# Weighting the last group's expert results at their copy out of PSUM, and adding them to rows in DRAM by the transfers

**Profiler page.** One profiled execution on the slowest core, in us unless ns is written; L12 is line 12 of the kernel. 1 busy time (PEld: TensorE's weight loads), 2 busy tenths in 40 slices (PEclk: granted clock), 3 DMA queues, 4 the chain that ended last, 5 costly groups with the idle time before them and its releaser, 6 DMA issues.

```text
span 895.5 us, 17654 instructions
## 1 busy us (share of the span) xinstructions
PE 775.3 (87%) x5706; PEld 675.6 (75%) x5707; DVE 507.6 (57%) x1552; ACT 337.6 (38%) x757; POOL 401.1 (45%) x407
## 2 busy tenths in 40 slices
PE   6999997999998799869998774989997999899990
PEld 3676765886888799757798773568987999799990
DVE  5556758745655644365554656696566563734443
ACT  1424524452435433234565342255635323122211
POOL 3002130105336455366555762443458466566652
PEclk9999999999999999989999987999999999999995
DMA  9000011003224545743234445203455676987745
GB/s 309 3 1 1 1 48 60 12 11 104 78 78 125 153 146 137 246 138 89 83 115 142 144 126 147 72 15 119 140 174 163 186 227 189 293 265 233 235 148 146
DMA packets 89838, 114.23 MB, mean 128 GB/s; under 512 B 10913, under 2 KB 64033, under 8 KB 89377
## 3 DMA queue, kind: packets, MB, share of 16 engines
q1 hardware_dynamic: 79776, 92.77, 33.8%
q0 software_dynamic: 9984, 20.47, 8.2%
HBM read 96.68 MB, written 16.52 MB: 126 GB/s over the span
## 4 chain that ended last, share of the span: by engine, by line
PE 65%; DVE 15%; DMA 5%; POOL 5%; ACT 4%; issue 4%; SPq 1%; DVEq 0%; POOLq 0%; ACTq 0%
PE PS L826 19%; PE PS L818 9%; PE PS L951 6%; PE PS L925 5%; PE PS L938 3%; PE PS L966 3%; PE PS L896 3%; PE PS L1006 3%; PE PS L891 3%; DMA tile_x<-rows,token_at 2%; POOL home L682 2%; PE PS L1015 2%; PE PS L811 1%; DVE con_sb L1700 1%; DVE X L1879 1%
## 5 line engine op out<-in xcount | busy, mean ns | idle before, releaser
L826 PE MATMUL PS<-tile_xT,weights_mem 128*128 128x128 f32 x2184 | 290.2, 279 | 17.8 <-ACT tile_xT L1278 7.3
L826 PEld LDWEIGHTS PS<-tile_xT,weights_mem 128*128 128x128 f32 x2184 | 271.1, 194 | 27.6 <-issue 14.5
L682 POOL DMA_INDIRECT home<-tile_y,home_at x156 | 155.6, 998 | 223.4 <-ACT tile_y L1278 176.8
L664 POOL DMA_INDIRECT tile_x<-rows,token_at x156 | 153.4, 983 | 120.9 <-DVE home_at L1713 54.6
L818 PE MATMUL PS<-expert_mem,hidT 128*128 x1092 | 151.5, 279 | 2.9 <-DVE hidT L1536 0.9
L1536 DVE TENSOR_TENSOR hidT<-act_g,PS 128x512 f32<-128x512 f32 (+1 forms) x140 | 87.2, 623 | 107.9 <-PE PS L826 85.1
L1289 ACT ACTIVATE act_g<-PS 128x512 f32<-128x512 f32 (+1 forms) x140 | 76.8, 549 | 169.9 <-PE PS L826 169.2
L818 PEld LDWEIGHTS PS<-expert_mem,hidT 128*128 128x128 f32 x1092 | 136.2, 194 | 6.0 <-issue 5.3
L1278 ACT ACTIVATE tile_y<-PS 128x128 f32<-128x128 f32 x117 | 32.5, 277 | 107.9 <-PE PS L818 107.6
L1278 ACT ACTIVATE attention_mem<-PS 128x512 f32<-128x512 f32 (+4 forms) x62 | 37.2, 608 | 79.6 <-PE PS L938 47.5
L951 PEld LDWEIGHTS PS<-attention_mem 128*128 128x128 f32 x512 | 60.3, 192 | 5.3 <-issue 3.3
(11 more groups left out here) (269 smaller groups left out, 1061.2 us busy)
## 6 DMA issues: line engine op xcount, KB each, us to landing
weights_mem<-in_wg SPq DMA_DIRECT2D x78, 256.0 KB, 3.3
weights_mem<-in_wu SPq DMA_DIRECT2D x78, 256.0 KB, 3.8
weights_mem<-in_wg SPq DMA_DIRECT2D x78, 176.0 KB, 2.4
weights_mem<-in_wu SPq DMA_DIRECT2D x78, 176.0 KB, 2.6
rows<-routed SPq DMA_DIRECT2D x4, 1024.0 KB, 5.5
normedT<-home SPq DMA_DIRECT2D x16, 256.0 KB, 4.7
routed<-home SPq DMA_DIRECT2D x16, 256.0 KB, 5.6
tile_x<-rows,token_at POOLq DMA_INDIRECT x156
```

The costliest lines, as they stand in the source:

```text
L664: pool.indirect_dma_start(tile_x[:, t % X_BUFS, :], None, rows[l][g], bass.IndirectOffsetOnAxis(ap=token_at[:, n % 2, t:t + 1], axis=0)).t ...
L682: pool.indirect_dma_start(home[l][g], bass.IndirectOffsetOnAxis(ap=home_at[:, n % 2, t:t + 1], axis=0), tile_y[:, t % Y_BUFS, :], None).th ...
L826: mm = nc.tensor.matmul(bank(tile_banks(alone, c % 2)[m], j * P, (j + 1) * P), weights_mem[:, c % W_BUFS, m, j * P:(j + 1) * P], tile_xT[: ...
```

**Old kernel.**

| | us |
|---|---|
| median of 3 runs | 897.72 (897.27 to 898.45) |
| profiled execution | 897.41 |
| its span | 895.5 |
| TensorE matmul busy | 775.3 (87%) |
| VectorE busy | 507.6 (57%) |
| GpSimd busy | 401.1 (45%) |
| ScalarE busy | 337.6 (38%) |
| GpSimd, scatters L682, x156 | 155.6, 998 ns each |
| GpSimd, gathers L664, x156 | 153.4, 983 ns each |

**Task.**

```python
x = hidden_states.reshape(-1, H)              # 4096 x 128
logits = x @ gate_w.T                         # 8 experts
routing_weights, selected = phi_routing(logits)   # two choices per token
wte = jnp.zeros((T, E), x.dtype).at[jnp.arange(T)[:, None], selected].add(routing_weights)
out = jnp.zeros_like(x)
for e in range(E):
    h = jax.nn.silu(x @ w1[e].T) * (x @ w3[e].T)      # 512 wide
    out = out + wte[:, e:e + 1] * (h @ w2[e].T)
# and outside: x = x + out
```

**Patch.** Only the last group (layer 1, group 1) is treated in a new way. A DRAM tensor `sums` is filled with the group's rows of `X`. The weights of the group's choices are stored in DRAM, and GpSimd loads each tile's 128 weights, one per slot, by an indirect transfer with 4 bytes per row. VectorE multiplies by them while it copies the result out of PSUM. GpSimd's transfer then adds the rows to `sums`, at the token's row; empty slots go to 128 unused rows. Because both choices of a token add to one row, a transfer is issued only when the one before has landed. The read-back, the weighting and the sums at the end are gone, and one transfer copies `sums` to the output. The weights are computed one tile earlier, and VectorE's loop over tiles is written out.

```diff
+        "unused_row": GTOK + 1 + p[:, None],
...
+    sums = nc.dram_tensor("sums", (GTOK + P, DIM), F32, kind="Internal").ap()
+    choice_weights = nc.dram_tensor("choice_weights", (P * 2 * GT, 1), F32, kind="Internal").ap()
...
+        def summed(l, g):
+
+            return (l, g) == (1, 1)
...
-            copy(tile_y[:, o, :], bank(tile_banks(alone, t % 2)[3], DIM, 2 * DIM)).then_inc(down_done, 1)
...
+            result = bank(tile_banks(alone, t % 2)[3], DIM, 2 * DIM)
+            if summed(l, g):
+                engine.wait_ge(slot_loaded[o], 16 * (t // X_BUFS + 1))
+                nc.vector.tensor_scalar(tile_y[:, o, :], result, slot_weight[:, t:t + 1], None, ALU.mult).then_inc(down_done, 1)
+            else:
+                copy(tile_y[:, o, :], result).then_inc(down_done, 1)
...
                     store_rows(l, g)
+                    if summed(l, g):
+                        sp.wait_ge(y_added, GROUPS)
+                        sp.dma_start(sums[0:GTOK, :].rearrange("(i p) d -> p i d", p=P), X[:, g * GT:(g + 1) * GT, :]).then_inc(sums_begun, 16)
+                        sp.dma_start(sums[GTOK:GTOK + P, :], X[:, g * GT, :]).then_inc(sums_begun, 16)
...
             for s in range(-1, EXPERT_TILES):
+                if s == 0:
+                    sp.wait_ge(last_weights, 1)
+                    sp.dma_start(choice_weights.rearrange("(p n) o -> p (n o)", p=P), weight[:, 1].rearrange("p k i -> p (k i)")).then_inc(weights_stored, 16)
...
-            results(1, 1)
-            stored(1)
-            sp.wait_ge(out_stored, 16 * GROUPS * (GT // HOME_TILES))
+            for u in range(Y_BUFS):
+                sp.wait_ge(tile_sent[u], 16 * buffer_before(1, 2, u))
+            sp.dma_start(out[GB:BATCH].rearrange("b (q r) d -> (b q) (r d)", q=P // GB), sums[0:GTOK, :].rearrange("(q r) d -> q (r d)", q=P)
+                         ).then_inc(out_stored, 16)
+            sp.wait_ge(out_stored, 16 * (GT // HOME_TILES + 1))
...
+            def slot(t):
+
+                pool.indirect_dma_start(slot_weight[:, t:t + 1], None, choice_weights,
+                                        bass.IndirectOffsetOnAxis(ap=weight_row[:, t:t + 1], axis=0)).then_inc(slot_loaded[t % X_BUFS], 16)
...
+                if s == -1 and summed(l, g):
+                    pool.wait_ge(weights_stored, 16)
+                    for t in range(X_BUFS):
+                        slot(t)
+                if s >= 1 and summed(l, g):
+                    t = s - 1
+                    pool.wait_ge(down_done, before + t + 1)
+                    if t == 0:
+                        pool.wait_ge(sums_begun, 32)
+                    else:
+                        o = (t - 1) % Y_BUFS
+                        pool.wait_ge(tile_sent[o], 16 * (buffer_before(l, g, o) + (t - 1) // Y_BUFS + 1))
+                    pool.indirect_dma_start(sums, bass.IndirectOffsetOnAxis(ap=home_at[:, n % 2, t:t + 1], axis=0),
+                                            tile_y[:, t % Y_BUFS, :], None, compute_op=ALU.add).then_inc(tile_sent[t % Y_BUFS], 16)
+                    if t + X_BUFS < EXPERT_TILES:
+                        slot(t + X_BUFS)
+                elif s >= 1:
-                if s >= 1:
...
-            combine([(1, 1, c) for c in range(GT // HOME_TILES)])
...
-            weigh(1, 1, range(GT // HOME_TILES))
...
-                if c == 0:
+                if c == -1:
                     weights1(1)
...
-            experts_alone(dve, step, 1, 1, tiles, last_but_one)
-            combine(1, 1, range(GT // HOME_TILES))
+            experts_alone(dve, step, 1, 1, tiles, last_but_one, loops=0)
```

More of the change, by code:

```diff
@@ L361, in two_layers @@
         number_at, empty, later = (sb(n, [P, EXPERT_TILES]) for n in ("number_at", "empty", "later"))
+        weight_from, weight_row = sb("weight_from", [P, EXPERT_TILES]), sb("weight_row", [P, EXPERT_TILES], I32)
+        slot_weight = sb("slot_weight", [P, EXPERT_TILES])
         expert_of = sb("expert_of", [1, 2 * GROUPS * EXPERT_TILES], I32)
@@ L446, in two_layers @@
         out_stored = sem("out_stored")
+        sums_begun, last_weights, weights_stored = sem("sums_begun"), sem("last_weights"), sem("weights_stored")
+        slot_loaded = [sem(f"slot_loaded{u}") for u in range(X_BUFS)]
         def at(buf, i):
@@ L513, in result_copy, with experts_alone @@
             at_least(engine, tile_sent[o], 16 * (buffer_before(l, g, o) + i + t // Y_BUFS))
-            copy(tile_y[:, o, :], bank(tile_banks(alone, t % 2)[3], DIM, 2 * DIM)).then_inc(down_done, 1)
-        def experts_alone(engine, step, l, g, others, between=nothing):
+            result = bank(tile_banks(alone, t % 2)[3], DIM, 2 * DIM)
[4 more added lines that the diff above has]
+                copy(tile_y[:, o, :], result).then_inc(down_done, 1)
+        def experts_alone(engine, step, l, g, others, between=nothing, loops=LOOPS):
             for c in range(-1, LOOP_FROM):
@@ L521, in experts_alone @@
                 between(c)
[L522 to L525, removed]
+            if loops:
+                with engine.Fori(0, loops) as i:
+                    for c in range(LOOP_FROM, LOOP_FROM + X_BUFS):
+                        step(l, g, c, i, alone=True)
+            for c in range(LOOP_FROM + X_BUFS * loops, EXPERT_TILES + 1):
                 step(l, g, c, alone=True)
@@ L1651, in weights1 @@
                 wait()
-                on(vec.reciprocal(weight[:, g], denom[:]))
+                if g == 0:
+                    on(vec.reciprocal(weight[:, g], denom[:]))
+                else:
+                    vec.reciprocal(weight[:, g], denom[:]).then_inc(last_weights, 1)
             def ranks(l, g, b):
@@ L1706, in tables @@
                 then(vec.tensor_copy(number_at[:], bank(b, 0, EXPERT_TILES)))
+                if summed(l, g):
+                    then(vec.scalar_tensor_tensor(weight_from[:], number_at[:], 2.0 * GT, bank(b, EXPERT_TILES, 2 * EXPERT_TILES), ALU.mult, ALU.add))
+                    on(vec.tensor_scalar(weight_row[:], weight_from[:], -2.0 * GT, 0.0, ALU.add, ALU.max))
                 then(vec.scalar_tensor_tensor(number_at[:], bank(b, EXPERT_TILES, 2 * EXPERT_TILES), float(P), number_at[:], ALU.mult, ALU.add))
@@ L1711, in tables @@
                 on(vec.tensor_scalar(token_at[:, n % 2], later[:], -1.0, 0.0, ALU.add, ALU.max))
+                if summed(l, g):
+                    then(vec.tensor_scalar(empty[:], empty[:], con("unused_row"), None, ALU.mult))
+                    vec.scalar_tensor_tensor(home_at[:, n % 2], later[:], -1.0, empty[:], ALU.add, ALU.add).then_inc(tables_done, 1)
+                    return
                 then(vec.tensor_tensor(empty[:], empty[:], con("padding"), ALU.mult))
```

**Predicted.** GpSimd's three indirect issues per tile were taken as the limit: 767.5 + 35 x 3.82 = 901, five last adds to 919, copy to 925, 2 us to 927; with later-landing adds, likeliest 932 us, range 912 to 962.

**After the run.** Run time went up by 7.0%.

The kernel takes 963.87 us (median; 950.18 to 964.77), 897.50 us before in the same comparison. The ratio is 1.070, 95% interval 1.064 to 1.076: slower. The ratio leaves out the run of 964.77 us as slow, being over 1.5% above the fastest, so it is a little under that of the medians, 1.074. The profiled execution took 963.61 us, its span is 961.7 us.

What follows compares the result with a forecast made beforehand.

Steps and rivals of the forecast that it cites:

- what sets the pace: Last group's tiles: a third indirect transfer makes GpSimd the limit, three costing 3.82 us per tile against TensorE's 2.87 us.
- the way to a faster kernel that the prediction named: Last group: 4-byte slot loads so cheap that three issues fit in 2.87 us, about 885 us; chance of faster 0.05.
- the end: After the last scatter: read-back, sums and stores give way to a 1 MB copy of 6.5 us, gaining some 13 us.
- the start: Fifth tile's gather waits for weights, their store and four slot loads (5.1 us), moving from 759.68 to about 767.5.
- hidden behind the two other issues: Per tile on GpSimd: an add's 3.5 us wait costs nothing extra if adding transfers are no slower than plain ones.
- The landing chain: Between successive adds in the last group: 0.97 + 0.30 + 2.22 = 3.5 us until the one before has landed.
- the condition: For the last group's add waits to stay hidden: an adding transfer is no slower than the plain one.
- The allowance of some 5 us that was made for late landings: Last group: adds probably land somewhat later than plain transfers, 35 us per us beyond hidden time; 927 became 932 us.
- The likeliest time: Whole kernel: 932 us, range 912 to 962 us, with chance of slower 0.93.

**Why the prediction gave the direction and fell short of the size.**

**The main cause.** The kernel became 66 us slower because GpSimd's cycle per expert tile of the last group grew from 2.96 to 4.92 us, and TensorE, which had set the pace, waited for its gathered rows (28.1 us in 22 waits). Two things hold that cycle up, nearly equal, and either is enough for most of the loss. One is the chain of adds: each add is issued only when the one before has landed in DRAM, about 4.8 us per tile (3.3 to 5.4 us until it lands, 0.75 us until the next issue starts). With the per-tile loads of slot weights left out, and the wait kept, the kernel took 963.80 us, the same as with them. The other is the three indirect issues on GpSimd, 4.47 us per tile: with the adds going to two tensors in turn, so that none waits for its neighbour, it took 940.81 us. With both taken away it took 902.17 us, so that together they make 61.7 of the 66 us. With plain writes in place of adds besides, it took 889.29 us, under the 898.90 us of the kernel before in that comparison.

**Right: what sets the pace.** The prediction said that a third indirect transfer per tile lifts GpSimd above TensorE's 2.87 us. It did: with plain writes in place of adds, three issues take 3.80 us where nothing waits, against 3.82 forecast, and with adds 4.47 us. A load of 4 bytes per row takes GpSimd 0.98 us, as long as the gather of 512 bytes per row. That refutes the way to a faster kernel that the prediction named, that a slot load would be nearly free.

**Right: the end.** From the last scatter's start to the end it is 10.0 in place of 22.4 us, a gain of 12.4 us; about 13 were predicted. The copy of 1 MB lands 6.0 us after its issue, against an estimate of 6.5.

**Right, and one thing left out: the start.** The fifth tile's gather was put at 767.5 us and came at 766.85. Not foreseen was the first add, 8.07 us until it landed, which held the second one back until 776.93 us. Adding is not the reason, since a plain write in its place took 7.74 us. From 768 to 777 us the transfers moved 293 to 321 GB/s, with loads of expert weights and read-backs of the group before issued just then; whether they made it late was not tested.

**Wrong: each add's wait for the one before is "hidden behind the two other issues".** This is the step that failed, and it failed in two sizes. The issue of an adding transfer was priced as that of a plain one, 0.97 us; it is 1.62 us. That makes three issues 4.47 and not 3.82 us, 22 us over 34 tiles. The landing chain was put at 3.5 us and hidden if an add is no slower than a plain scatter. That sum of 0.97 + 0.30 + 2.22 us counted the issue twice, as the 2.22 us of a plain landing run from the issue's start, and had 0.30 us where 0.75 us go by before GpSimd starts the next issue; a plain write's turn with nothing beside it is 2.97 us. An add lands 3.2 to 3.4 us behind its issue's start at the undisturbed end, and up to 5.7 us in the stretch where tiles run. Its turn of about 4.8 us is above even the three issues. Nor was the condition enough: plain writes with all three issues took 4.20 us per tile and 935.14 us, as some landings still came too late. The allowance of some 5 us that was made for late landings was far too small: 34 x 4.92 = 167 us stand where 35 x 3.82 = 134 us were summed. The likeliest time, 932 us, came out 32 us too low. The median of 963.87 us lies 2 us above the range of 912 to 962 us, and the ratio of 1.070 on 897.50 us gives 960 us, just inside: that is owed to the width of the range, as the pace per tile was 1.1 us too low.

**What no run settled.** Why an add needs 3.3 us in some places and 5 us in others. Loads of expert weights fit: with the slot loads left out, ten of the chain's 33 adds had at most 31 GB/s of transfers beside them and landed in 3.26 to 3.53 us, four of these in the middle of the group, before 880 us, while the 23 others, beside 105 to 260 GB/s, took 3.36 to 5.40 us. A run without the weight loads was not made, so that stays a coincidence in time. Nor was a chain tried that waits only where two tiles can share a token: the reference gives a token two different experts, so tiles of one expert share none. One of four executions of the changed kernel took 950.18 us, at a granted clock of 0.972 where the profiled one had 0.953; what of the time hangs on that clock stays open too.

**The rule behind the chain.** The Trainium skill, in "DMA: Bandwidth & Descriptors", under "Rules for kernel authors", says that an accumulating transfer reads its destination and writes it later, with nothing holding the bytes in between, and that the earlier transfer's semaphore must be waited for. That is why adds that can meet in one row wait for each other; no run here leaves that wait out for adds to one tensor. The Trainium skill, on the same page under "Anatomy of one DMA", puts the fixed cost of a transfer at about 2.0 us, most of it the write's receipt. A plain scatter with nothing beside it agrees, with 2.22 us from the start of its issue; an add, at 3.2 us and more, does not.

**What to carry to other kernels.**

Work moved from the end into a pipelined stage is priced per turn of that stage and against the engine that issues it: here 12 us at the end were bought with 2 us in each of 34 turns. Transfers that must add to the same rows form a chain whose turn is issue plus landing plus wake-up, and that chain has to be shorter than the turn of the stage, or be split over several destinations; what it costs to put two destinations together again was not measured here. Where two limits lie close together, taking one away can show nothing (963.80 against 963.87 us), so both have to be lifted in one run before either is cleared.

**What was not expected of the hardware.**

- An indirect transfer that adds takes GpSimd 1.62 us to issue, one that writes 0.97 us, for the same 128 rows of 512 bytes; with adds to two tensors in turn and no slot loads, an add and a gather with their gaps set 3.18 us per tile, so this is real occupation.
- Issue time did not follow the bytes: 0.98 us for 128 rows of 4 bytes, 0.96 us for 128 rows of 512 bytes.
- After a wait for a landed transfer, GpSimd needs about 0.75 us until its next issue starts, and 0.30 us where it doesn't wait.
- TensorE's granted clock fell in the slowed stage. From 820 to 840 us it is 0.91 and was 1.00 before the change. At 861.61 us 16 matmuls took 3.47 us, and 1.95 us at 866.23: the granted clock was 0.59 and 0.55 in the two stretches from 861.6 to 865.6 us, as at 1.2 in place of 2.4 GHz for most of them, and 1.00 on either side. TensorE had been idle between tiles, waiting for gathered rows. The pace was not set by the clock in the run with two tensors, where GpSimd had hardly any idle time but its gaps.
